# Order of the matmuls in two projections: the two column halves of each output block computed abreast instead of one after the other

**Trace summary.** How to read it: one execution, slowest core, us unless ns; L and a number is a source line. 1 busy time by engine, 2 the same in 40 slices (tenths; PEclk the granted TensorE clock), 3 DMA queues, 4 the chain that set the end, 5 groups by cost and what they waited for, 6 DMA issues and landing times.

```text
span 1989.1 us, 36857 instructions; the slowest of 8 cores (1977.1 to 1989.1 us)
## 1 busy us (share of the span) xinstructions
PE 1915.3 (96%) x11906; PEld 1142.6 (57%) x11906; DVE 1307.4 (66%) x1950; ACT 735.1 (37%) x1590; POOL 462.7 (23%) x931
## 2 busy tenths in 40 slices
PE   3897999999999999999999899999999999999999
PEld 2774776678766776678665344444444444444444
DVE  4416645556877777777875876767667676676763
ACT  2212656563223322233321533444334443344431
POOL 2002212113444444344445111110111101111010
PEclk8998999999999999999999999999999999999999
DMA  9942667552443244324337644444444444444432
GB/s 199 169 83 88 172 171 197 154 173 92 121 120 99 80 128 120 111 75 127 120 107 216 185 98 104 105 105 96 88 96 96 104 104 80 96 96 104 95 71 75
DMA packets 411966, 234.97 MB, mean 118 GB/s; under 512 B 354304, under 2 KB 355328, under 8 KB 410368
## 3 DMA queue, kind: packets, MB, share of 16 engines
q1 hardware_dynamic: 375872, 135.35, 27.1%
q0 software_dynamic: 17472, 63.72, 13.3%
q10 hardware_dynamic: 18432, 33.56, 6.0%
HBM read 157.82 MB, written 50.33 MB: 105 GB/s over the span
## 4 chain that ended last, share of the span: by engine, by line
PE 81%; DMA 5%; DVE 5%; issue 4%; POOL 2%; ACT 1%; SPq 1%; DVEq 0%; ACTq 0%; POOLq 0%
PE psG L860 24%; PE psO L1010 22%; PE psG L995 15%; PE psO L872 10%; PE psBU L995 5%; DMA w<-w13T 2%; PE psO L829 1%; PE psBU L811 1%; DMA f1h<-TO 1%; SPq L304 1%; DMA B2T<-b 1%; PE psO L914 1%; DVE SM L1127 1%; PE psO L881 1%; DVE X L1118 1%
## 5 line engine op out<-in xcount | busy, mean ns | idle before, releaser
L860 PE MATMUL psG<-ZT,w 128*128 128x256 bf16 x5040 | 578.4, 275 | 18.7 <-DVE GV L1110 11.3
L860 PEld LDWEIGHTS psG<-ZT,w 128*128 128x128 bf16 x5040 | 491.7, 99 | 96.7 <-issue 31.0
L1010 PE MATMUL psO<-f2q,HQT 128*128 128x512 fp8e4 x2048 | 446.9, 379 | 0.0
L995 PE MATMUL psG<-f1q,X 128*128 128x512 fp8e4 x1536 | 343.9, 380 | 2.3 <-DVE PRE L1331 2.2
L1010 PEld LDWEIGHTS psO<-f2q,HQT 128*128 128x128 bf16 x2048 | 200.6, 98 | 241.4
L784 ACT ACTIVATE H<-PRE 128x512 f16<-128x512 f32 x256 | 160.9, 629 | 461.9 <-DVE PRE L1331 457.7
L670 ACT ACTIVATE GS<-psG 128x256 bf16<-128x256 f32 x352 | 133.6, 381 | 418.7 <-PE psG L860 410.6
L872 PE MATMUL psO<-w2sb,GV 128*128 128x512 bf16 x1256 | 285.4, 380 | 0.0
L995 PEld LDWEIGHTS psG<-f1q,X 128*128 128x128 bf16 x1536 | 150.4, 98 | 185.9 <-issue 6.8
L1110 DVE TENSOR_TENSOR GV<-GS,psG 128x256 bf16<-128x256 bf16 x336 | 140.0, 417 | 160.4 <-ACT GS L670 149.9
L872 PEld LDWEIGHTS psO<-w2sb,GV 128*128 128x128 bf16 x1256 | 119.7, 98 | 160.1 <-issue 32.0
(11 more groups left out here) (112 smaller groups left out, 1728.3 us busy)
## 6 DMA issues: line engine op xcount, KB each, us to landing
HQT<-HB SPq DMA_DIRECT2D x512, 64.0 KB, 2.1
X<-x SPq DMA_DIRECT2D x32, 512.0 KB, 4.5
xoh<-X SPq DMA_DIRECT2D x32, 512.0 KB, 4.8
TQ<-f1T ACTq DMA_DIRECT2D x64, 256.0 KB, 3.8
TQ<-f2T ACTq DMA_DIRECT2D x64, 256.0 KB, 3.5
TQ<-f1T POOLq DMA_DIRECT2D x64, 256.0 KB, 3.9
TQ<-f2T POOLq DMA_DIRECT2D x64, 256.0 KB, 3.7
XO<-xoh SPq DMA_DIRECT2D x32, 512.0 KB, 3.4
```

What stands on the lines that cost most here:

```text
L860: mm = e.matmul(psG[n % 3][0:fsz, k * TT:(k + 1) * TT], w13[:, at:at + fsz], zt(t)[:, c, :], start=(c == 0), stop=(c == NC - 1))
L995: mm = e.matmul(PS6[n % 4][:], XQT[i % 2][:, c // 2, :, c % 2], f1q[:, c, g * 512:(g + 1) * 512], start=(c == 0), stop=(c == NC - 1))
L1010: mm = e.matmul(PS7[i % 2][h], HQT[i % 3][:, fc // 2, :, fc % 2], f2q[:, fc, h * 512:(h + 1) * 512], start=(fc == 0), stop=(fc == F2 // 12 ...
```

**Timings so far.**

| what | before |
|---|---|
| median of 3 runs (lowest to highest) | 1995.33 us (1993.21 to 1996.87) |
| the profiled execution: its time, its span | 1990.63 us, 1989.1 us |
| TensorE busy | 1915.3 us, 96% |
| VectorE busy | 1307.4 us, 66% |
| `down` matmuls (line 872), busy | 285.4 us |
| `dn` matmuls (line 1010), busy; idle ahead of them | 446.9 us; 0.0 us |
| matmuls and weight loads on TensorE | 11906 and 11906 |
| granted TensorE clock of the cores | 0.990 to 0.996 |

**Reference program.**

```python
def _L0_attn_ref(x, ...):          # layer one, on x = layernorm(x)
    u = _rmsnorm(x, ssm_norm_w)
    Bu = einsum('btd,nd->btn', u, B_w)
    h = lam * h + bu_t             # a scan over the rows, 256 states
    x = x + einsum('btn,dn->btd', hs, C_w) + D_skip * u
    z = _rmsnorm(x, ffn_norm_w)
    gate = silu(einsum('btd,fd->btf', z, w1))      # 1024 -> 2736
    val = einsum('btd,fd->btf', z, w3)
    ffn = einsum('btf,df->btd', gate * val, w2)    # 2736 -> 1024, "down"
    return x + ffn

def bitlinear(x, w, b):            # rows to 8 bits, weights to -1, 0, 1
    return einsum('bsd,fd->bsf', act_quant(rmsnorm(x)), weight_quant(w)) + b

def _L0_ffn_ref(x, w1, b1, w2, b2):  # layer two, on x = layernorm(x)
    h = gelu(bitlinear(x, w1, b1))       # 1024 -> 4096
    return bitlinear(h, w2, b2)          # 4096 -> 1024, the second product

x = x + _L0_attn_ref(_layernorm(x), ...)
x = x + _L0_ffn_ref(_layernorm(x), ...)
```

**Patch.**

`down` gets a part of the slices (0 to 10, then 11 to 21) where it got a column half, and issues both halves of a slice behind one another; the signal `p_o` comes after the second part. `dn` issues both halves of each chunk behind one another, and its two signals come with the last two matmuls. The callers stay as they were.

```diff
-        def down(t, b, h):
+        def down(t, b, part):
+
             if 1 < t < NT - 1:
                 q.wait_ge(v_w3, 2 * (t + 1) + b + 1)
             else:
                 q.wait_ge(v_ev, 2 * (t - 1) + b + 1)
-            for fs in range(NF):
+            for fs in range(11 * part, 11 * (part + 1)):
                 fsz = FSL[fs][1]
                 q.wait_ge(v_gv, index(t, fs) + 1)
-                mm = e.matmul(psO[b][:, h * 512:(h + 1) * 512],
-                              gvs(t, fs)[:, b * 128:(b + 1) * 128],
-                              w2sb[0:fsz, fs, h * 512:(h + 1) * 512],
-                              start=(fs == 0), stop=(fs == NF - 1))
-            if h:
+                for h in range(2):
+                    mm = e.matmul(psO[b][:, h * 512:(h + 1) * 512],
+                                  gvs(t, fs)[:, b * 128:(b + 1) * 128],
+                                  w2sb[0:fsz, fs, h * 512:(h + 1) * 512],
+                                  start=(fs == 0), stop=(fs == NF - 1))
+            if part:
                 mm.then_inc(p_o, 1)
@@ def dn(i)
-            for h in range(2):
-                for fc in range(F2 // 128):
+            for fc in range(F2 // 128):
+                for h in range(2):
                     if i == 0 and fc % 8 == 0:
                         q.wait_ge(d_f2[fc // 8], 16)
                     mm = e.matmul(PS7[i % 2][h], HQT[i % 3][:, fc // 2, :, fc % 2],
                                   f2q[:, fc, h * 512:(h + 1) * 512],
                                   start=(fc == 0), stop=(fc == F2 // 128 - 1))
-                mm.then_inc(p_m7, 1)
+                    if fc == F2 // 128 - 1:
+                        mm.then_inc(p_m7, 1)
```

**Estimate beforehand.** TensorE was taken to bound layer two and the down blocks. 5 us saved in 30 down blocks, about 3.3 us after lost tiles, less 0.7 us at the end, left 2.6 us: 1992.7 us, range 1988.5 to 1996.5 us.

**Effect.** The kernel needs nearly the same time, 0.31% more.

| | before | after |
|---|---|---|
| median (lowest to highest), 9 runs each | 1995.33 us (1991.39 to 2158.57) | 2000.23 us (1998.31 to 2006.35) |
| ratio to before, 95% interval | 1 | 1.0031 (1.0021 to 1.0041) |
| span of the profiled execution, slowest core | 1989.1 us | 1999.8 us |
| mean span of the eight cores | 1984.0 us | 1993.3 us |

What follows compares the result with a forecast made beforehand.

Steps and rivals of the forecast that it cites:

- no change over 0.2%: Whole kernel: time within 0.2% of before, chance 0.63; faster by over 0.2% had 0.29, slower 0.08.
- In some five or six of the 15 tiles it is lost: Layer one: down-block saving lost where waits run through ternary-weight stores and VectorE; 5 us becomes about 3.3 us.
- The gain in the other tiles: Layer one: down-block saving kept outside the five or six lost tiles, about 3.3 us in all.
- No weight load is saved and the second product does not change: Layer two: as many loads as matmuls, each 98 ns load hidden behind 215 ns matmuls, so the same cost.
- The saving in the down block: Each down block: one visit to the 48-row shape instead of two, about 0.165 us saved, 5 us for 30 blocks.
- The 9.48 us: Down block: 44 matmuls at 215.5 ns each; the excess of 0.33 us over it was put at the 48-row slice.
- The two final additions behind the last matmul: End of program, second product: both additions now come after the last matmul, adding one addition, about 0.7 us.
- The strongest way to a slower time: Layer two: VectorE slips by one 0.75 us addition and TensorE waits in all 32 blocks, giving about 2016 us.

**Why the prediction was wrong.**

Forecast were 1992.7 us, with 1988.5 to 1996.5 us as the range, and most likely no change over 0.2%; measured were 2000.23 us, 0.31% slower.

**The main cause.** The change saves 0.21 us in each down block, and this brings TensorE's 16 KB instruction fetch among the packets of a store of ternary weights in tiles 6 to 10, where before it began just behind them (in tile 7 it was over before they moved). The store lands 3.2 to 4.2 us after its issue instead of 1.9 to 2.2 us, in 35 of 72 cases where the kernel before had none; VectorE waits for it with both of its buffers full, and TensorE then waits for VectorE: 18.8 us in all on the mean core instead of 8.0. Behind 11 of these stores TensorE's granted clock also fell to 0.5, for 3.4 or 6.8 us after the wait, an estimated 2.6 us on the mean core. The 0.21 us of 30 blocks are saved all the same, 6.3 us, and layer one ends 7.3 us later. That the fetch is the cause and not the new order of matmuls is shown three times. The kernel before with only the two 48-row slices of a block brought together, so with the same 0.21 us, is 0.30% slower and has 30 such late stores. The changed kernel with its first block in each tile made as long as before has none and a ratio to before of 0.9998. The changed kernel with 180 empty waits at its very start, which move the fetches against the tiles and leave the order of work as it is, has none and a ratio of 0.9971, although its first matmul comes 8.5 us later.

**"In some five or six of the 15 tiles it is lost": this is the step that failed.** The chain of waits was read rightly: there tiles end through the ternary stores and VectorE. But it was concluded that TensorE's 0.21 us there come to nothing. TensorE's progress also sets when its own instruction fetch goes out, on the same DMA engines as the stores that the chain runs through. Behind the late stores tiles 7 to 11 came out 1.20 to 2.55 us longer, 10.1 us in sum, where zero was put down.

**The gain in the other tiles: too much was expected.** Tiles 12 to 15, without late stores ahead of them, together came out 0.4 us longer, where 0.42 us each would have been the saving: it was lost there too. And with the late stores gone, in the kernel with 180 empty waits, layer one ended only 0.6 us earlier on the mean core than before, where the prediction had 3.3 us; about 1.1 us of the difference are the late start that the waits cause. That the forecast gain would have come without the late stores is not shown.

**No weight load is saved and the second product does not change: right.** Matmuls and loads are 11906 each in both kernels, and the second product takes 446.9 us of busy time in both.

**The saving in the down block: right, and a little small.** The prediction had 0.165 us for one visit less to the 48-row shape and measured was 0.21 us, 9.81 to 9.60 us a block; three tiles in which nothing else bound TensorE became 0.47, 0.46 and 0.42 us shorter. The 9.48 us that the prediction took for a block with no such visit were 0.09 us too many: less a second visit of 0.21 us, 9.60 us leave 9.39 us. The Trainium skill has a rule for such a gap, in "TensorEngine Tiling (Array Packing)", Key Properties: a change of the tiling mode drains TensorE. The gaps of 0.42 us on both sides of the 48-row loads agree with it, if a load of 48 rows counts as another mode; no run here tried other numbers of rows.

**The two final additions behind the last matmul: right in kind.** They took 1.41 us together at the end of the slowest core, and from the start of the last matmul to the end of the kernel the mean core took 0.42 us longer, where 0.7 us had been put down. The timeline of the end of after, where the kernel before had one addition 6.9 us ahead of the other:

```profile
1994.91 1.41 DVE L1395 SCALAR_TENSOR_TENSOR XO<-psO,IV,XO 128x512 f32<-128x512 f32 x2 [11.27 <-PE psO L1012]
```

The strongest way to a slower time that the prediction gave, that VectorE falls behind in each of the 32 blocks of layer two by these additions, did not happen: 842.4 us from the first to the last matmul of the second product in both. The sign was missed for another reason than the one named.

**What stays open.** The mean core lost 9.3 us in the profiled executions, of which 7.3 us lie in layer one, 0.4 us at the end, and 1.7 us between the layers, where TensorE waits for VectorE's first results of layer two (`PRE`). That stretch differs from core to core by 3.2 us before and by 6.3 us after. The mean core has 8.1 us at the lower granted clock in it after and 4.9 us before, which by the same estimate is 1.6 us of the 1.7; whether the change brings that about or it is chance was not tried. Nor do the records name the DMA engine of a packet: that the missing pair of the store stood behind the fetch on one engine is read from the counts and from the time of its landing, and the last 1.0 to 1.5 us before the landing are not accounted for. Why the fetch of tile 7 moved from inside the block to behind it is open too.

**What to carry to other kernels.**

A fetch of TensorE's own instructions is DMA traffic, one packet for some 258 of them here. Its place moves against the loop by the difference between the instructions of one round and a multiple of 256; a loop near such a multiple, as here (1010 to 1024), keeps meeting it at nearly the same point for many rounds. Where a chain runs through small stores with little slack, look for packets of the kind "instruction" beside them before you believe that a change in compute has cost time, and move the fetch with empty waits to test it; see from the trace what the waits themselves cost (64 cost nothing here, 180 put off the first matmul by 8.5 us). A saving on an engine off the chain is not worth zero by itself: ask what goes out earlier with it. And when waits have grown, read the granted clock behind them, for the work there can be slower too.

**What the runs showed of the hardware.**

- One 16 KB instruction packet takes 0.9 to 1.6 us on its DMA engine in these places, and a store of 64 KB over all 16 engines that meets it lands 1.3 to 2.3 us late. In "DMA: Bandwidth & Descriptors", Queues, rings and completion order, the Trainium skill says that each DMA engine goes round its queues by whole packets; the traces agree as far as they go: each of the 35 late stores landed after the fetch had run out, by 0.97 to 1.52 us. They do not show which DMA engine a packet was on.
- 0.2 us decide: a fetch that began 10.64 to 10.88 us after the start of the down block always made the store late, and one from 10.89 to 11.60 us did so in some cases and not in others. In tile 8 it began at 10.9 to 11.4 us in before and at 10.8 to 11.5 us in after, so in the later part a start alone does not tell which goes first; the store's landing does.
- Behind waits of TensorE of 1.95 to 3.39 us the granted clock fell to 0.5 (1.2 GHz) in 11 places of after, for 3.4 us in nine and for 6.8 us in two. At 0.50 it did 29 matmuls of 256 columns in 5.97 us, at 1.00 it did 57 in 6.00 us.
- Two matmuls with the same stationary operand, one behind the other, cost 215 ns each at 512 columns, no less than two with different ones, and each has its own weight load of 98 ns.
- Going from 128-row to 48-row loads and back costs about 0.21 us a visit.
